# A graph attention kernel whose preparation, G product and per-unit order are rewritten over all engines

## What was changed

Tiles 0 to 7 are turned by DMA too, and tiles 0 to 11 have their statistics taken ahead of unit 0 and tiles 0 to 9 their planes; TensorE's transposes of h and their copies are gone. VectorE takes moments and a first guess of the root, and GpSimd does the twelve operations of the three Newton steps and a small copy as signal. The sums over the biases (`edge_row`) are matmuls with one output row between those of M. G is made in two halves of 256 query columns: the first ahead of unit 0, the second between the scores of units 0 and 1; its planes are split between ScalarE and VectorE. Within a unit the low planes, statistics and additions of o change places, and the loads of x tiles 20 to 31, W_v and b_v go out later.

```diff
+POOL_ROOT_OPS = 12
...
-ROOTS = (range(0, 4), range(4, 8), range(8, 12), range(12, 16), range(16, 24), range(24, 32))
-STATS_IN = {0: range(8, 12), 1: range(12, 16), 2: range(16, 20), 3: range(20, 24),
-            4: range(24, 26), 5: range(26, 28), 6: range(28, 30), 7: range(30, 32)}
-ROOTS_IN = {0: 2, 1: 3, 3: 4, 7: 5}
-TURNS = {1: (8, 9, 10), 2: (11, 12, 13), 3: (14, 15)}
-TURNS.update({n: (8 + 2 * n, 9 + 2 * n) for n in range(4, 12)})
+ROOTS = tuple(range(t, t + QUAD) for t in range(0, TILES, QUAD))
+STATS_IN = {0: range(12, 16), 2: range(16, 18), 3: range(18, 20)}
+STATS_IN.update({n: range(12 + 2 * n, 14 + 2 * n) for n in range(4, 10)})
+ROOTS_IN = {0: 3, 3: 4, 5: 5, 7: 6, 9: 7}
+LOW_IN = {0: (10,), 1: (11,), 2: (12, 13), 3: (14, 15)}
+LOW_IN.update({n: (8 + 2 * n, 9 + 2 * n) for n in range(4, 12)})
+DVE_RECTIFIED = (1, 3, 5, 7)
...
+        def g_slot(half, c):
+            bank = ht_bank if c >= 2 else o_bank[half]
+            return bank, slice(c % 2 * G_COLS, c % 2 * G_COLS + G_COLS)
...
+            for t in range(QUAD):
+                load_first_x(t)
             load_w(1)
-            load_first_x(0)
-            load_first_x(1)
             load_w(2)
-            load_first_x(2)
-            load_first_x(3)
+            load_x(1)
             load_w(3)
-            load_x(1)
+            load_x(2)
             load_adj(0)
-            load_x(2)
+            for t in range(QUAD):
+                turn_h(t)
             load_adj(1)
             load_x(3)
+            for t in range(QUAD, 2 * QUAD):
+                turn_h(t)
             load_adj(2)
             load_x(4)
+            turn_h(8)
+            turn_h(9)
+            load_x(5)
             load_adj(3)
-            load_x(5)
-            sp.dma_start(wv_all[:, :, :], wv_t.rearrange("(k p) n -> p k n", p=P)).then_inc(wv_loaded, 16)
-            sp.dma_start(bv_all[:, :], bv.rearrange("(o n) -> o n", o=1).partition_broadcast(P)
-                         .rearrange("p o n -> p (o n)")).then_inc(bv_loaded, 16)
-            load_x(6)
...
             for n in range(UNITS):
+                for t in LOW_IN.get(n, ()):
+                    turn_h(t)
                 if n >= 1:
                     turn_p(n - 1)
                 if n + ADJ_BUFS < UNITS:
                     load_adj(n + ADJ_BUFS)
-                for t in prepared_in(n):
-                    turn_h(t)
+                if n < 2:
+                    load_x(6 + n)
+                if n == 2:
+                    sp.dma_start(wv_all[:, :, :], wv_t.rearrange("(k p) n -> p k n", p=P)).then_inc(wv_loaded, 16)
+                if n == 3:
+                    sp.dma_start(bv_all[:, :], bv.rearrange("(o n) -> o n", o=1).partition_broadcast(P)
+                                 .rearrange("p o n -> p (o n)")).then_inc(bv_loaded, 16)
                 if n == UNITS - 2:
                     sp.wait_ge(wv_hi_ready, KC)
                     sp.wait_ge(wv_lo_ready, KC)
...
+            for b, tiles in enumerate(ROOTS):
+                span = slice(tiles[0], tiles[-1] + 1)
+                r, done = rstd[:, span], POOL_ROOT_OPS * b
+                pool.wait_ge(guess_ready, 3 * b + 3)
+                for i in range(3):
+                    at = done + 4 * i
+                    if i:
+                        pool.wait_ge(root_seq, at)
+                    gp.tensor_tensor(newton[:, span], r, r, ALU.mult).then_inc(root_seq, 1)
+                    pool.wait_ge(root_seq, at + 1)
+                    gp.tensor_tensor(newton[:, span], newton[:, span], var_eps[:, span], ALU.mult).then_inc(root_seq, 1)
+                    pool.wait_ge(root_seq, at + 2)
+                    gp.tensor_scalar(newton[:, span], newton[:, span], -0.5, 1.5, ALU.mult, ALU.add).then_inc(root_seq, 1)
+                    pool.wait_ge(root_seq, at + 3)
+                    root = gp.tensor_tensor(r, newton[:, span], r, ALU.mult).then_inc(root_seq, 1)
+                pool.wait_ge(root_seq, done + POOL_ROOT_OPS)
+                gp.tensor_copy(rstd_done[:, b:b + 1], r[:, 0:1]).then_inc(rstd_ready, 1)
...
+            def edge_row(bank, w, w_loaded, j, e):
+
+                pe.wait_ge(w_loaded[e], 16)
+                pe.wait_ge(b_loaded[j], 16)
...
+
+            def project_g(half, c, ks):
+                bank, at = g_slot(half, c)
+                for k in ks:
+                    if half == 0:
...
+            for e in range(KC):
+                last = e == KC - 1
+                product_m(e, 0)
+                edge_row(w_row_bank, wk_all, wk_loaded, 0, e)
+                product_m(e, 1)
+                edge_row(u_bank, wq_all, wq_loaded, 1, e)
+                if last:
+                    pe.wait_ge(ones_ready, 1)
+                    pe.wait_ge(square_sum_ready, 2)
+                    pe.wait_ge(b_part_ready, 1)
+                    pe.matmul(total_bank, ones[:, :], scalar_part[:, :], start=True, stop=True).then_inc(total_ready, 1)
+                product_m(e, 2)
+                rest()
+                product_m(e, 3)
+                if not last:
+                    rest()
+            pe.wait_ge(row_copied, 1)
+            pe.wait_ge(factors_ready, 1)
...
+            pe.wait_ge(row_copied, 2)
+            pe.matmul(u_bank[:, :], ones[0:1, :], edge_rows[0:1, 1, :], start=True, stop=True).then_inc(u_row_ready, 1)
+            pe.wait_ge(moved[0][0], 16 * QUAD)
+            project_g(0, 0, range(KC - 1))
+            project_g(0, 2, range(KC - 1))
+            project_g(0, 0, range(KC - 1, KC))
+            project_g(0, 1, range(KC))
+            project_g(0, 2, range(KC - 1, KC))
+            project_g(0, 3, range(KC))
 
             for n in range(UNITS):
                 score(n, 0)
                 if n == UNITS - 1:
                     turn_o(0)
                 score(n, 1)
+                if n == 0:
+                    pe.wait_ge(g_lo_ready, KC)
+                    for c in range(KC):
+                        project_g(1, c, range(KC))
...
+            squares_of(0)
+            rectify(0)
+            rectify(2)
+            squares_of(1)
+            for t in range(QUAD):
+                high_h(t)
+            squares_of(2)
+            squares_of(3)
+            rectify(4)
+            rectify(6)
+            for t in range(QUAD, 2 * QUAD):
+                high_h(t)
+            act.wait_ge(scale_ready, 1)
+            for k in range(KC):
+                high_m(k)
+            act.wait_ge(g_shift_ready, 1)
+            high_g(0, 0)
+            high_g(0, 1)
+            for t in (8, 9):
                 rectify(t)
                 high_h(t)
...
+                if n == 0:
+                    for t in LOW_IN[0]:
+                        rectify(t)
+                        high_h(t)
+                exp(n)
+                high_p(n)
+                if n == 0:
+                    high_g(1, 0)
+                    high_g(1, 1)
+                if n >= QT:
+                    find_fade(n)
+                for t in LOW_IN.get(n + 1, ()):
                     rectify(t)
                     high_h(t)
...
-            def roots(b):
+            def moments(b):
                 tiles = ROOTS[b]
                 span = slice(tiles[0], tiles[-1] + 1)
-                r, done = rstd[:, span], (ROOT_OPS - 1) * b
...
+                v.tensor_scalar(neg_mean[:, span], mean_var[:, span, 0], -1.0, None, ALU.mult).then_inc(neg_mean_ready, 1)
                 v.tensor_scalar(var_eps[:, span], mean_var[:, span, 1], EPS, H_SCALE ** -2, ALU.add, ALU.mult
-                                ).then_inc(root_seq, 1)
-                dve.wait_ge(root_seq, done + 1)
-                guess_root(r, var_eps[:, span]).then_inc(root_seq, 1)
-                for i in range(3):
-                    at = done + 2 + 3 * i
-                    dve.wait_ge(root_seq, at)
-                    v.tensor_tensor(newton[:, span], r, r, ALU.mult).then_inc(root_seq, 1)
-                    dve.wait_ge(root_seq, at + 1)
-                    v.scalar_tensor_tensor(out=newton[:, span], in0=newton[:, span], scalar=-0.5, in1=var_eps[:, span],
-                                           op0=ALU.mult, op1=ALU.mult).then_inc(root_seq, 1)
-                    dve.wait_ge(root_seq, at + 2)
-                    v.scalar_tensor_tensor(out=r, in0=newton[:, span], scalar=1.5, in1=r, op0=ALU.add, op1=ALU.mult
-                                           ).then_inc(root_seq, 1)
-                dve.wait_ge(root_seq, done + ROOT_OPS - 1)
-                v.tensor_scalar(neg_mean[:, span], mean_var[:, span, 0], -1.0, None, ALU.mult).then_inc(rstd_ready, 1)
+                                ).then_inc(guess_ready, 2)
+                dve.wait_ge(guess_ready, 3 * b + 2)
+                guess_root(rstd[:, span], var_eps[:, span]).then_inc(guess_ready, 1)
...
+            def part_g(half, c):
+                bank, at = g_slot(half, c)
+                dve.wait_ge(g_ready, 2 * half + 2)
```

(186 more changed lines are left out.)

143 lines of the change are left out of this document (29 added, 114 removed).

## What the kernel has to compute

```python
h = relu((x - mean(x)) / sqrt(var(x) + 1e-5))      # x: 4096 x 512
q = h @ W_q.T + b_q;  k = h @ W_k.T + b_k;  v = h @ W_v.T + b_v
z = (q @ k.T) / sqrt(512) * adj                    # adj: 4096 x 4096, 0 or 1, sparse
z = where(z == 0, -10000, z)
out = x + relu(softmax(z, axis=1) @ v)
```

## The kernel as it stood

| | |
|---|---|
| time, median of 3 runs | 275.42 us (274.63 to 275.57) |
| the profiled execution | 275.37 us, span 273.6 us on the slowest core (271.0 to 273.6) |
| busy: TensorE, VectorE, ScalarE, GpSimd | 237.6, 176.4, 109.3, 1.2 us |
| chain of waits by engine | TensorE 63%, VectorE 16%, ScalarE 10%, issue 7%, DMA 3% |
| first score matmul of unit 0 | 63.45 us from the start |
| DMA moved | 37.16 MB in 65503 packets, 59600 of them under 512 B |

### Profiler output for the unedited kernel

How to read it: one execution, slowest core, us unless ns; L and a number is a source line. 1 busy time by engine, 2 the same in 40 slices (tenths; PEclk the granted TensorE clock), 3 DMA queues, 4 the chain that set the end, 5 groups by cost and what they waited for, 6 DMA issues and landing times.

```text
span 273.6 us, 3046 instructions; the slowest of 8 cores (271.0 to 273.6 us)
## 1 busy us (share of the span) xinstructions
PE 237.6 (87%) x1050; PEld 111.3 (41%) x1050; DVE 176.4 (64%) x394; ACT 109.3 (40%) x176; POOL 1.2 (0%) x9
## 2 busy tenths in 40 slices
PE   7999979719961969992999999999999999869984
PEld 6444454305420424440444444444444443424443
DVE  1493359453939778949889867888866585543145
ACT  4245150693091563074763147755525413030010
POOL 1000000000000000000000000000000000000000
PEclk9999997977996899999899999999999999998999
DMA  5999998100246397627987817899840354412112
GB/s 130 239 340 299 339 354 287 48 1 2 77 84 127 102 151 153 153 43 135 177 170 167 164 69 141 184 202 183 201 90 9 70 86 144 77 34 46 38 38 77
DMA packets 65503, 37.16 MB, mean 136 GB/s; under 512 B 59600, under 2 KB 59856, under 8 KB 64464
## 3 DMA queue, kind: packets, MB, share of 16 engines
q1 hardware_dynamic: 65488, 36.97, 57.1%
HBM read 21.24 MB, written 1.05 MB: 81 GB/s over the span
## 4 chain that ended last, share of the span: by engine, by line
PE 63%; DVE 16%; ACT 10%; issue 7%; DMA 3%; SPq 0%; DVEq 0%
PE o_bank L407 25%; PE z_bank L395 20%; PE z_bank L363 6%; PE ht_bank L367 5%; PE z_bank L431 5%; DVE stats L661 4%; ACT r_buf L522 3%; DVE s_buf L718 2%; DVE s_buf L732 2%; DMA pT<-p_pair 2%; ACT p_pair L564 2%; DMA hT<-wq 1%; ACT s_buf L553 1%; DVE mask L726 1%; ACT hT L536 1%
## 5 line engine op out<-in xcount | busy, mean ns | idle before, releaser
L407 PE MATMUL o_bank<-h_all,pT 128*128 128x512 f16 x384 | 89.3, 390 | 16.1 <-DMA pT<-p_pair 16.1
L395 PE MATMUL z_bank<-hT,g_pair 128*128 128x512 f16 x384 | 85.9, 381 | 0.0
L407 PEld LDWEIGHTS o_bank<-h_all,pT 128*128 128x128 f16 x384 | 38.2, 100 | 64.4 <-DMA pT<-p_pair 18.1
L395 PEld LDWEIGHTS z_bank<-hT,g_pair 128*128 128x128 f16 x384 | 37.7, 98 | 45.2 <-issue 0.7
L522 ACT ACTIVATE r_buf<-h_all,neg_mean 128x512 f32<-128x512 f32 x30 | 21.3, 712 | 54.0 <-DVE neg_mean L686 54.0
L553 ACT ACTIVATE s_buf<-s_buf,exp_bias,kappa 128x1024 f32<-128x1024 f32 x16 | 19.8, 1237 | 53.1 <-DVE neg_exp_bias L740 53.1
L745 DVE TENSOR_TENSOR p_pair<-s_buf,p_pair 128x1024 f16<-128x1024 f32 x16 | 19.6, 1225 | 26.7 <-ACT p_pair L564 26.7
L718 DVE SCALAR_TENSOR_TENSOR s_buf<-z_bank,q_bias,adj_buf 128x512 f32<-128x512 f32 x32 | 23.8, 742 | 10.5 <-PE z_bank L395 10.5
L694 DVE SCALAR_TENSOR_TENSOR h_all<-r_buf,rstd,h_all 128x512 f16<-128x512 f32 x32 | 23.1, 747 | 8.6 <-ACT h_all L530 8.6
L530 ACT ACTIVATE h_all<-r_buf,rstd 128x512 f16<-128x512 f32 x32 | 23.0, 721 | 1.0
L661 DVE BATCH_NORM_STATS2 stats<-h_all 128x6 f32<-128x512 f32 x32 | 20.1, 679 | 2.6 <-DMA h_all<-x 2.6
(11 more groups left out here) (98 smaller groups left out, 148.3 us busy)
## 6 DMA issues: line engine op xcount, KB each, us to landing
adj_buf<-adj_t SPq DMA_DIRECT2D x16, 512.0 KB, 4.5
h_all<-x SPq DMA_DIRECT2D x7, 1024.0 KB, 21.8
hT<-wk SPq DMA_DIRECT2D x4, 256.0 KB, 6.7
hT<-wq SPq DMA_DIRECT2D x4, 256.0 KB, 7.3
h_all<-x SPq DMA_DIRECT2D x4, 256.0 KB, 8.1
wv_all<-wv_t SPq DMA_DIRECT2D x1, 1024.0 KB, 28.4
wv_all<-x SPq DMA_DIRECT2D x1, 1024.0 KB, 6.4
out<-wv_all SPq DMA_DIRECT2D x3, 256.0 KB, 2.6
```

Source lines behind the costliest of these rows:

```text
L395: mm = pe.matmul(z_bank[i % Z_BANKS][:, :], g_pair[:, b, k, c * P:(c + 1) * P], hT[:, k_group % 2, half, a, k, :], start=(k == 0 and m == ...
L407: mm = pe.matmul(o_bank[n % 2][:, :], pT[n % 2][:, b, j, :], h_pair[:, GROUP_TILES * k_group + j, a, :], start=(j == 0 and m == 0), stop=( ...
```

## On the chip

The kernel now needs 5.5% less time.

The change takes the kernel from 275.5 us (median of 4 runs; the 275.42 us above is that of the first 3) to 259.55 us (median of 4 runs, 258.05 to 261.07): a ratio of 0.9445, 95% interval 0.9398 to 0.9493. The profiled execution took 261.07 us, with a span of 259.3 us on its slowest core and of 252.7 to 259.3 us over the eight.

A forecast was written before the change was run, and what follows sets the result against it. Taking TensorE to bound the kernel from unit 6 on and DMA to limit the stage before, it summed 48 + 62 + 137.6 = 247.6 us, plus 1.8 us between span and time and some 1 us slow clock: 250.5 us, between 243 and 261.

The forecast's parts named there:

- what moves the start of the scores: Ahead of unit 0: tiles 4 to 7 prepared during product M and turned by DMA, scores starting 15 us earlier.
- half of G being enough: Ahead of unit 0: only half of G is needed there, some 5 us of matmuls, plus 3 us for its split.
- The start of the scores: First part, up to unit 0's first score: 48 us instead of 63.45, so 15 us earlier.
- From there to unit 6: Second part, first score to unit 6: 62 us instead of 72.5, 10 us gained; TensorE's work there 57 us.
- 5 us were added for waits: First score to unit 6: waits of 2 to 3 us each remain for G's second half and the first transposes.
- for which the forecast had about 1: At the start of the scores: a slow clock adds some 1 us, taking 249.4 to 250.5 us.
- DMA as the limit of this stage: First score to unit 6: DMA limits the gain, with eight more tiles to turn and loads in the same queue.
- From unit 6 to the end: Last stage, from unit 6's scores: bound by TensorE's blocks of 24 matmuls of 5.18 us, stays at 137.6 us.
- relief for VectorE: First score to unit 6: VectorE loses the Newton steps; with statistics and low planes moved, roughly 10 us a unit.
- Its case for a slower kernel: Units 0 to 5 queue-paced at 13.5 us each, start at 58 us, GpSimd delaying planes: about 278 us; slower, chance 0.03.

## Afterwards

### Why the prediction was right in its outcome, and where its steps failed

The forecast was 250.5 us, between 243 and 261; measured were 259.55 us, 16 us less than before. The direction was right, the gain smaller than the 25 us forecast, and the range holds the time with 1.5 us to spare. By stages the span of 259.3 us is 1.8 us below the forecast to the first score, 8.7 us above it from there to unit 6, and 4.8 us above it behind unit 6.

**Main cause of the gain.** Tiles 4 to 7 of h (statistics, roots, planes, turn) are now made while TensorE is busy with M, instead of behind the scale. With that work put back behind the scale (and with it the statistics of tiles 8 to 11, and two loads ahead of the turns) the kernel took 273.0 us, so this order carries some 13 us. The forecast named it as what moves the start of the scores. It then gave half of G being enough as a second reason; with all of G ahead of unit 0 the kernel took 260.6 us, so that is worth 1 us at most. The 13 us are a part of more than 16: with the Newton steps of the root back on VectorE the kernel took 251.4 us, so the change without its steps on GpSimd gains about 24 us, and GpSimd's latency takes 8 of them back. The other 11 or so (24 less 13, an estimate that adds up two separate runs) come from parts of the change that no run took apart.

**The start of the scores, forecast 48 us, was 46.25 us (63.45 before).** The size was right, but it is not the mark that matters. With tiles 4 to 7 late, the first half score started at 45.1 us and the kernel was some 13 us slower; with all of G first, it started at 55.8 us and the kernel was 1 us slower. What the mark leaves out is how long TensorE then stands: 17.95 us ahead of the second half score of unit 0 in the first case, and no wait within units 0 to 2 in the second, where its 5.2 us for G were only done sooner.

**From there to unit 6, forecast 62 us, was 70.7 us (72.5 before).** This step failed in size. Ten blocks of 5.18 us and the 5.2 us of G's second half are 57 us, and 5 us were added for waits. TensorE's waits in this stage after are 0.72 and 0.36 us for planes of G, 4.20 and 0.54 us for pT and 2.85 us for turned h, together 8.7 us. Two blocks behind waits also ran slow: 7.73 us where 5.2 is the rule, and 4.25 us where 2.6 is, another 4 us, for which the forecast had about 1. These rows of the changed kernel show both, the DMA engines full throughout and the clock down only from the 4.20 us wait on (columns: stretch, its length, busy time of TensorE, its weight loads, VectorE, ScalarE, GpSimd, then granted clock, DMA share, GB/s):

```profile
60.00:70.00 10.00, 8.31 (x38) 3.41 (x36) 9.06 (x25) 4.12 (x8) 4.51 (x13) 1.00 1.07 312
70.00:80.00 10.00, 7.12 (x22) 2.79 (x23) 7.47 (x12) 5.84 (x10) 0.00 (x0) 0.66 0.99 223
80.00:100.00 20.00, 16.62 (x73) 7.12 (x72) 12.26 (x24) 8.59 (x12) 3.50 (x13) 0.96 1.07 188
```

The forecast named DMA as the limit of this stage. For the first weigh that holds: with the turn of p issued 4.8 us sooner, weigh started 0.25 us sooner and the time stayed (260.5 us). For the rest it is only a part. With statistics and roots of tiles 16 to 31 a unit earlier, DMA was nearly as full between 80 and 100 us (share 1.05 against 1.07), yet the wait for turned h in unit 4 was gone, no second block ran slow, and this stage took 65.5 us on the slowest core. Nor did all cores of the changed kernel need 70.7 us: the best took 64.1 us, 2 us above the forecast, with no wait for turned h. So the 8.7 us by which the step missed are waits and a lowered clock that the slowest core had in full; why the earlier roots help here is not shown.

**From unit 6 to the end, forecast unchanged at 137.6 us, was 142.4 us.** This is the step that failed in kind, and all eight cores show it (141.8 to 144.2 us). The forecast took the stage to be bound by TensorE because it had been, and counted moving the Newton steps to GpSimd as relief for VectorE. Its case for a slower kernel did name GpSimd's serial steps as a delay of every high plane, but in units 0 to 5, at 13.5 us a unit and 278 us in all. What came was one unit of 13.4 us in every two, behind unit 6. In fact the change gave this stage a new wait. Roots come at the end of an odd unit, and the planes that need them stand ahead of the second evacuation of the next. On GpSimd the root took from 140.62 to 145.2 us; ScalarE and then VectorE stood for it (VectorE 1.8 us in unit 4, 2.6 in unit 6, 3.5 in units 8 and 10), and two units took 22.8 us where TensorE needs 20.7. With statistics and roots a unit earlier, and nothing else changed, the kernel took 252.6 us, the stage about 137.5 us; with the Newton steps back on VectorE it took 251.4 us. So GpSimd's latency costs 7 to 8 us of what the change gains elsewhere, about 5 of them behind unit 6. Without it the forecast of 250.5 us would have been off by 1 to 2 us. With the steps on VectorE that is in part luck, as the start was then 4.6 us below the forecast and the middle 8.3 us above it.

**Left open.** With tiles 4 to 7 late, the kernel reached unit 6 at 126.3 us, still 9.6 us ahead of the kernel before, and lost part of it behind unit 6. Between the scores of unit 0 and those of unit 6 TensorE waited for 2.1 us in all in that kernel; in the kernel before, its waits for pT there were 16.1 us, and the chain of waits ran in units 0 to 3 through VectorE's statistics of four tiles (2.38 us each time, between two evacuations), its Newton steps in three of these units, and ScalarE's planes. Whether fewer preparations within units 0 to 3 or the new order of VectorE's work inside a unit brings these 9.6 us was not tried.

### What to carry to other kernels

Ask of every operation that is moved to an engine with spare time how long its chain takes there and who stands at its end: 2 us of work on a busy VectorE were 8 us cheaper for the kernel than 4.6 us of latency on an idle GpSimd, and with the steps started a unit earlier the two came out within about 1 us of each other. A stage that was bound by one engine stays so only as long as no other loop in it grows past that engine's pace, so write down the length of each loop (here 20.7 us on TensorE, 22.8 us over VectorE, GpSimd and ScalarE). And pull what the second half of the first unit needs into the shadow of the work ahead; the first matmul's start alone says little. Look at all cores too: the time is the slowest one's, and here it had waits that others had not.

### What the runs showed of the hardware

A Newton operation on four columns took about 0.20 us on GpSimd and 0.16 us on VectorE; from start to start of dependent ones it was 0.28 us on GpSimd and 0.20 us on VectorE. So twelve of them and a copy took 3.6 us when undisturbed (34.98 to 38.54 us of the changed kernel), against 1.9 us for nine and a copy on VectorE.

GpSimd's first operation of a batch behind unit 0 was not undisturbed. In the timeline of the changed kernel it takes six times as long while VectorE subtracts two tensors in SBUF, and the next is back at 0.20 us as VectorE reads PSUM. It is not the idle time ahead of it: the first row is that of a batch that also came after a pause, next to VectorE's copies from PSUM:

```profile
34.98 0.20 POOL L369 TENSOR_TENSOR newton<-rstd 128x4 f32<-128x4 f32 x1 [6.75 <-DVE rstd L657]
...
140.59 1.22 DVE L762 TENSOR_TENSOR p_pair<-s_buf,p_pair 128x1024 f16<-128x1024 f32 x1
140.62 1.24 POOL L369 TENSOR_TENSOR newton<-rstd 128x4 f32<-128x4 f32 x1 [18.23 <-DVE rstd L657]
141.72 0.74 DVE L735 SCALAR_TENSOR_TENSOR s_buf<-z_bank,q_bias,adj_buf 128x512 f32<-128x512 f32 x1
141.94 0.20 POOL L371 TENSOR_TENSOR newton<-newton,var_eps 128x4 f32<-128x4 f32 x1
```

The same pair stands at 163.43 and 163.44 us, 1.22 and 1.27 us long. The Trainium skill, page "GPSIMD Engine Reference", section 1 (Specifications), says that GpSimd shares its SBUF interfaces with VectorE and contends with VectorE instructions that have two SBUF inputs; the trace agrees, with 1.24 us against 0.20 us.

A DMA transpose holds the SyncE queue itself, not only the DMA engines: the next DMA was issued only behind it (a turn of p at 67.51 us for 3.46 us, the load of adj at 71.01 us). In the changed kernel the queue was at one turn of p for 1.8 to 2.9 us behind unit 6, where the DMA share is about 0.6, and for 3.5 us between 60 and 70 us, at a share of 1.07; in the kernel that issued this turn 4.8 us sooner, right behind two loads, for 7.74 us.
